# Token shift made in the copy out of PSUM, on ACT and DVE, in place of shift products on PE

### Which function is being tuned?

```python
def shift_token(t):
    t1, t2 = jnp.split(t, 2, axis=-1)
    t2 = jnp.pad(t2, ((0, 0), (1, 0), (0, 0)))[:, :-1]
    return jnp.concatenate([t1, t2], axis=-1)

def _layer(x, wqkv, qs, ksc, wo, lg, lb, w1, b1, w2, b2):
    h = shift_token(x)
    qkv = h @ wqkv
    q, k, v = jnp.split(qkv, 3, axis=-1)
    ...
    q, k = rotary_xpos(l2norm(q) * qs, l2norm(k) * ksc)
    o = local_attention(q, k, v)
    x = x + o @ wo
    h = shift_token(x)
    h = (h - mu) / jnp.sqrt(var + 1e-05) * lg + lb
    a, g = jnp.split(h @ w1 + b1, 2, axis=-1)
    return x + (a * jax.nn.gelu(g, approximate=False)) @ w2 + b2

# whole, 16 samples of 256 tokens, 128 features
x = x + _layernorm(_L0_attn_ref(_layernorm(x), ...))
x = x + _layernorm(_L0_ffn_ref(_layernorm(x), ...))   # two _layer
```

### Which lines change?

In layer attention the tile's h is transposed whole. Out of PSUM, ACT copies the first 64 features (partitions 0 to 63) to the same columns of `xTs`, and DVE the last 64 to columns one further on. `xTs` has one column more, and its column 0 is preset to zero on GpSimd. The projections of a tile wait for ACT's copy of that tile and for DVE's copies of it and of the tile before it in the sample. DVE has one step more for each stream and layer, and the lists of turns are new for all engines. The shift products of the feed-forward half stay.

```diff
--- before.py
+++ after.py
@@ -35,7 +35,7 @@
 WARM_UPS = 4
 FILLERS = 10
 STREAMS = SAMPLES_PER_CORE * TILES
-PRESETS = 3 + 2 * STREAMS + SAMPLES_PER_CORE * (1 + DEPTH)
+PRESETS = 3 + 2 * STREAMS + SAMPLES_PER_CORE * (1 + 2 * DEPTH)
 
 
 def shape_constants():
@@ -155,7 +155,7 @@
         kT1 = per_sample("first_kT", [P, TOK])
         v1 = per_sample("first_v", [P, TILES, DH + 1])
         p1 = per_stream(lambda i: sb(f"p1_{i}", [P, TILES, 2, PAIRS, P]))
-        xTs = per_sample_layer("xTs", [P, TOK])
+        xTs = per_sample_layer("xTs", [P, TOK + 1])
         kT = per_sample_layer("kT", [P, PAIRS, TOK])
         v8 = per_sample_layer("v8_", [P, TILES, HEADS, DH + 1])
         vm = per_sample_layer("vm", [P, HEADS, DH + 1])
@@ -188,6 +188,7 @@
         y_ready = signal("normed_ready")
         xT_ps = signal("xT_or_shifted_half_in_psum")
         xT_sb = signal("xT_in_sbuf")
+        xT_late = signal("shifted_half_of_xT_in_sbuf")
         qkv_ps = signal("qkv_in_psum")
         sq_ready = signal("squares_ready")
         kv_sb = signal("v_in_sbuf")
@@ -325,6 +326,7 @@
                 pool.memset(v1[s][:, :, DH], 1.0).then_inc(s_init, 1)
                 for l in range(DEPTH):
                     pool.memset(v8[s][l][:, :, :, DH], 1.0).then_inc(s_init, 1)
+                    pool.memset(xTs[s][l][:, 0:1], 0.0).then_inc(s_init, 1)
             pool.wait_ge(s_init, PRESETS)
 
             def parts(i):
@@ -441,7 +443,7 @@
                             act.activation(identw[half(e), :], ident[half(e), half(e)], copy).then_inc(s_wb, 1)
                     yield
                     act.wait_ge(xT_ps[i], 2 + 3 * l)
-                    act.activation(xTs[s][l][:, cols(t)], A[:, 0:P], copy).then_inc(xT_sb[i], 1)
+                    act.activation(xTs[s][l][half(0), cols(t)], A[half(0), 0:P], copy).then_inc(xT_sb[i], 1)
                     for part, bank in ((K, A), (Q, B)):
                         yield
                         act.wait_ge(qkv_ps[i], qkv_at(l, part))
@@ -624,6 +626,9 @@
                     if l == 0 and i == 0:
                         yield
                         fill_rotary_tables()
+                    yield
+                    dve.wait_ge(xT_ps[i], 2 + 3 * l)
+                    dve.tensor_copy(xTs[s][l][half(1), 1 + t * P:1 + (t + 1) * P], A[half(1), 0:P]).then_inc(xT_late[i], 1)
                     for part, bank in ((K, A), (Q, B)):
                         yield
                         rotary_products(part, bank)
@@ -769,15 +774,12 @@
                                   start=True, stop=True).then_inc(qkv_ps[i], 1)
 
                     yield
+                    pe.wait_ge(h_ready[i], 1 + 2 * l)
+                    transposes(A, h[i][l][:, :]).then_inc(xT_ps[i], 1)
+                    yield
+                    pe.wait_ge(xT_sb[i], 2 + 2 * l)
                     for before in range(t + 1):
-                        pe.wait_ge(h_ready[s * TILES + before], 1 + 2 * l)
-                    pe.transpose(A[half(0), 0:P], h[i][l][:, half(0)], ident[:, :])
-                    ins = pe.matmul(A[half(1), 0:P], h[i][l][:, half(1)], shift[:, :], start=True, stop=(t == 0))
-                    if t:
-                        ins = pe.matmul(A[half(1), 0:1], h[i - 1][l][:, half(1)], corner[:, 0:1], start=False, stop=True)
-                    ins.then_inc(xT_ps[i], 1)
-                    yield
-                    pe.wait_ge(xT_sb[i], 2 + 2 * l)
+                        pe.wait_ge(xT_late[s * TILES + before], 1 + l)
                     if l == 0:
                         pe.wait_ge(s_lv, 16 * LAYER_LOADS)
                     project(A, K)
@@ -887,22 +889,22 @@
 
 TURNS = {
     "sync": (
-        "13311023"
+        "13130231"
     ),
     "gpsimd": (
-        "10230012132300001121122233330123011001012223233301230123"
+        "10320101223000031112122323330210300222201111333320312031"
     ),
     "scalar": (
-        "0010310123122001123012201233302013323001001210030201221031000110203213122113301132322212233330330020"
-        "13111010211322203331020122301103203132220000123311133010122232303322331203012011012223333"
+        "0102101031232001123010122301323032323000110210001102132000320310022132332311011232221122333120333000"
+        "20222031011120220010322112333221301132213221320233000330011211331133033223122003003133111"
     ),
     "vector": (
-        "0123001122303100200131232130230001122101023321103320213030121013001121031232031022213233010321223320"
-        "031312230130203102121233310100212012013332323"
+        "0123010122330101012010321032001020231113203022323330112200303121221200003102220200321311021312221133"
+        "33131223330031123023220310302131322010203203301113131"
     ),
     "tensor": (
-        "4444444404410312320101201201301203231232330011023020103120102103210231031031221210332031231031032102"
-        "13232120323103201021320321301301202130323021203120312312301323"
+        "4444044410212344430101201012013013232321230301012020032310012301230213010322120132123210320203012132"
+        "32100123132123032310213212303023012103213023230131301032310131"
     ),
 }
```

More of the change, by code:

```diff
@@ L771, in layer_attention @@
                     yield
-                    for before in range(t + 1):
-                        pe.wait_ge(h_ready[s * TILES + before], 1 + 2 * l)
-                    pe.transpose(A[half(0), 0:P], h[i][l][:, half(0)], ident[:, :])
-                    ins = pe.matmul(A[half(1), 0:P], h[i][l][:, half(1)], shift[:, :], start=True, stop=(t == 0))
-                    if t:
-                        ins = pe.matmul(A[half(1), 0:1], h[i - 1][l][:, half(1)], corner[:, 0:1], start=False, stop=True)
-                    ins.then_inc(xT_ps[i], 1)
+                    pe.wait_ge(h_ready[i], 1 + 2 * l)
+                    transposes(A, h[i][l][:, :]).then_inc(xT_ps[i], 1)
                     yield
                     pe.wait_ge(xT_sb[i], 2 + 2 * l)
+                    for before in range(t + 1):
+                        pe.wait_ge(xT_late[s * TILES + before], 1 + l)
                     if l == 0:
```

### What did one profiled run look like?

How to read it: one execution, slowest core, us unless ns; L and a number is a source line. 1 busy time by engine, 2 the same in 40 slices (tenths; PEclk the granted TensorE clock), 3 DMA queues, 4 the chain that set the end, 5 groups by cost and what they waited for, 6 DMA issues and landing times.

```text
span 142.1 us, 3745 instructions; the slowest of 8 cores (141.0 to 142.1 us)
## 1 busy us (share of the span) xinstructions
PE 131.0 (92%) x1452; PEld 95.9 (67%) x1452; DVE 100.4 (71%) x308; ACT 91.6 (64%) x251; POOL 51.8 (36%) x81
## 2 busy tenths in 40 slices
PE   7998899999877889999999899999998999999990
PEld 2754349677643345678899895766575888987980
DVE  0576714269999999988484647999998363666993
ACT  3066993474023377999979633697699999564620
POOL 6060000011134598959211003619999300112032
PEclk9999999999999999999999999999999999999999
DMA  4747999100000000300300000000000510000011
GB/s 57 216 85 169 266 249 217 43 5 7 0 0 0 0 0 5 75 2 5 75 5 2 5 0 0 0 0 2 5 0 0 128 31 0 5 0 0 2 37 37
DMA packets 8050, 6.15 MB, mean 43 GB/s; under 512 B 3125, under 2 KB 6753, under 8 KB 8033
## 3 DMA queue, kind: packets, MB, share of 16 engines
q1 hardware_dynamic: 7745, 5.66, 16.4%
q10 hardware_dynamic: 288, 0.26, 1.2%
HBM read 4.60 MB, written 0.26 MB: 34 GB/s over the span
## 4 chain that ended last, share of the span: by engine, by line
PE 36%; DVE 23%; ACT 16%; POOL 15%; issue 8%; POOLq 1%; DVEq 0%
PE ps L710 8%; POOL ta L354 7%; POOL ta L344 6%; ACT ta L471 5%; PE ps L688 5%; PE ps L715 4%; DVE st L531 4%; ACT tc L477 3%; PE ps L833 3%; PE ps L754 3%; PE ps L742 3%; PE ps L768 3%; DVE mv L532 3%; DVE hid L659 2%; PE ps L814 2%
## 5 line engine op out<-in xcount | busy, mean ns | idle before, releaser
L333 POOL TENSOR_TENSOR rstd<-arg,halfpow 128x1 f32<-128x1 f32 x24 | 13.2, 555 | 77.2 <-DVE arg L535 48.1
L768 PE MATMUL ps<-wqkv_s,xTs 128*128 128x512 f32 x48 | 23.6, 608 | 0.7 <-ACT xTs L444 0.7
L344 POOL TENSOR_TENSOR ta<-ta,tb 128x512 f32<-128x512 f32 x16 | 20.3, 1278 | 2.7 <-DVE tb L616 2.7
L354 POOL TENSOR_TENSOR ta<-ta,rn 128x512 f32<-128x512 f32 x16 | 16.5, 1044 | 7.4 <-ACT rn L398 6.5
L471 ACT ACTIVATE ta<-ps,nmax 128x128 f32<-128x128 f32 x64 | 18.1, 410 | 0.9 <-DVE nmax L635 0.8
L710 PE MATMUL ps<-ident,ta 128*128 128x128 f32 x84 | 13.1, 282 | 2.2 <-POOL ta L354 1.3
L710 PEld LDWEIGHTS ps<-ident,ta 128*128 128x128 f32 x84 | 9.2, 140 | 8.6 <-POOL ta L354 4.3
L635 DVE TENSOR_REDUCE nmax<-ps 128x4 f32<-128x512 f32 x16 | 10.7, 685 | 4.8 <-PE ps L814 4.8
L768 PEld LDWEIGHTS ps<-wqkv_s,xTs 128*128 128x128 f32 x48 | 8.0, 189 | 6.5 <-issue 5.3
L862 PE MATMUL ps<-xT,w_s 128*128 128x128 f32 (+1 forms) x96 | 11.8, 276 | 0.0
L448 ACT ACTIVATE tc<-ps 128x512 f32<-128x512 f32 x16 | 9.5, 596 | 3.4 <-PE ps L768 3.4
(11 more groups left out here) (102 smaller groups left out, 273.7 us busy)
## 6 DMA issues: line engine op xcount, KB each, us to landing
wqkv_s<-in_L_ffn_wqkv_dram SPq DMA_DIRECT2D x2, 768.0 KB, 12.0
vm<-v SPq DMA_DIRECT2D x8, 130.0 KB, 2.4
w_s<-in_L_ffn_w_dram SPq DMA_DIRECT2D x1, 682.0 KB
wo_s<-in_L_ffn_wo_dram SPq DMA_DIRECT2D x1, 512.0 KB, 15.3
xin<-in_L_attn_x_dram SPq DMA_DIRECT2D x4, 64.0 KB, 4.0
wq_s<-in_L_attn_Wq_dram ACTq DMA_DIRECT2D x1, 256.0 KB, 4.0
wout_s<-in_L_attn_Wout_dram SPq DMA_DIRECT2D x1, 256.0 KB, 4.0
rot<-in_rot_dram SPq DMA_DIRECT2D x1, 256.0 KB, 6.0
```

The lines of the kernel that those rows point to most:

```text
L333: pool.tensor_tensor(rstd[i][:, :], arg[i][:, :], halfpow[:, :], ALU.pow).then_inc(rstd_ready[i], 1)
L344: pool.tensor_tensor(t1[i][:, this], t1[i][:, this], t2[i][:, this], ALU.add).then_inc(qk_rot[i], 1)
L354: pool.tensor_tensor(x, x, rn[i][:, heads_of[part]].unsqueeze(2).broadcast_to([P, HEADS, DH]), ALU.mult).then_inc(rot_n[i], 1)
L768: pe.matmul(bank, xTs[s][l][:, cols(t)], wqkv_s[l][:, columns[part]], start=True, stop=True).then_inc(qkv_ps[i], 1)
```

### How long did it take before?

| what | value |
|---|---|
| time, three runs | 143.8, 144.08, 146.19 us; median 144.08 |
| profiled execution | 143.81 us; span of the slowest core 142.1 us, of all cores 141.0 to 142.1 |
| busy | PE 131.0 us (92%), PE weight loads 95.9, DVE 100.4 (71%), ACT 91.6 (64%), POOL 51.8 (36%) |
| chain that ended last | PE 36%, DVE 23%, ACT 16%, POOL 15%, issue 8% |
| granted TensorE clock | 0.992 to 1.0 on the eight cores |

### What was predicted before the run?

The prediction took PE to bound most of the kernel, with DVE also full where layer attention begins. From 144.1 us it took 1.2 us, some 0.7 net from the work and 0.5 from the new order: 142.9 us, range 139.8 to 146.0.

### Did it help?

Slower: a run takes 10.1% more time than it did.

The kernel after took 158.44 us (four executions, 158.15 to 158.7) against 144.02 us before (143.8 to 146.19): a ratio of 1.1014, 95% interval 1.0988 to 1.1039. It is slower by 10%, and the forecast of 142.9 us with a range of 139.8 to 146.0 missed.

The account below looks back on a forecast made before the run.

Parts of the forecast that it names:

- the term for the new order of the turns: Whole kernel: the new order acts on waits everywhere; given 0.5 us of gain since PE's order follows shorter steps.
- The rival named as strongest: Layer starts: PE idles for copies behind DVE work, four times 1.0 us, about 146.9 us; slower by over 2% given 0.14.
- PE's saving: Layer attention: four second tiles at 0.49 us and four first tiles at 0.3 us, about 3.2 us less on PE.
- DVE's addition: Starts of layers: eight 64x128 copies from PSUM, at most 0.28 us each, about 2.2 us, where DVE is full.
- ACT's copies: Copies in layer attention: they keep their columns and so, by estimate, their time.
- The piece of DVE work: DVE work ahead of the copies the projections wait for: pieces of 0.68 us.
- 0.7 us of net gain by the shares of the chain: Chain that ended last: PE's 36% of 3.2 us wins 1.2, DVE's 23% of 2.2 us loses 0.5.

### Why was the prediction wrong?

- **The main cause.** The kernel after is slower because the new order of the steps in its first 15 us makes TensorE's granted clock fall from 1.00 to 0.81 at about 12 us on at least one pair of cores, in every execution, and it stays there to the end. With nothing but that early order taken over, the kernel before took 158.25 us instead of 143.93 and its clock fell in 6 of 6 executions; with nothing but that early order put back, the kernel after took 144.34 us, 1.002 times the time of the kernel before (0.9986 to 1.0055), and fell in 2 of 10, as the kernel before on the same chip does in 3 of 13. The cores of one execution show the price: 156.3 to 156.7 us at a clock near 0.825, 140.5 and 141.1 us at 1.000.
- **The step that failed** is the term for the new order of the turns: the prediction said that no row prices it, and gave it 0.5 us of gain. It cost some 14 us (158.25 against 143.93 us with its first 15 us alone). The sum has no term for the clock: it was shown as 0.992 to 1.0 on all cores, and the prediction took it to stay without saying so. The rival named as strongest, 146.9 us from projections that wait for a copy queued behind DVE work, was another mechanism, and even its time is far below the 158.44 us measured.
- **What the fall agrees with.** The level, 0.81 or about 1.95 GHz, and that it holds are what the Trainium skill, TensorE: Matmul & The Clock Gate, tells of the peak-current limiter in Part 1; by that rule the trace agrees on the level and on its holding (0.81 from 12 us to the end). The page speaks of the whole die, while 98 pairs fell early in these runs and never a core without its pair, with the other pair of the die often at 1.00. That current is the reason is the page's statement; no run here measured it.
- **What in the early order does it** is only partly known. With the new early order PE was busy 4.00 of the 4 us from 8 to 12 us on all 24 cores of three profiled executions (the kernel after, and the kernel before with the whole new order or with its first 15 us alone), and DVE 2.5 to 3.5; 8 of these cores kept their clock. Of the kernel before, which kept its clock on all eight, two cores were at 4.00 as well, and a core of the kernel after with the dummy products moved back fell at 3.28. So how full PE is there decides nothing on one core. Closing PE's pause with the three late dummy products is not it: without them there the kernel after fell in 5 of 5 executions (159.44 us), with them there the kernel before fell in none of 5. DVE's order is not enough to undo it either (4 of 4 fell with it put back, 159.66 us). With the order of PE, ACT and GpSimd put back, 6 of 6 executions still fell (159.28 us), but only 11 of 24 pairs; on that chip the kernel before has 9 of 28, so how much of the cause lies there stays open.
- **The kernel before falls at times too.** It fell early in 1 of 7, 3 of 13 and 5 of 7 executions on three further chips, and by its times (143.8 to 146.19 us) in none of 4 on the first. On the last of the three its median was 158.93 us; the kernel after was not run there, but it would hardly look slower. So the 10% are the difference between a kernel that falls at times and one that fell in all 4 of its executions.
- **The terms of the work.** PE's saving was forecast as 3.2 us and was smaller: between one core before and one core after whose clock held, 131.0 and 128.3 us busy, it is 2.7, but by the mean of the eight cores before (130.5 us) and of the four after whose clock stayed at 0.98 or more (128.6 us) it is 1.9. DVE's addition was forecast as at most 2.2 us, by a bound of 0.28 us for a copy; a copy took 0.296 us, 2.4 us for eight, and DVE's busy time rose by 2.9. ACT's copies, forecast to keep their time, went from 0.278 to 0.265 us. The piece of DVE work that the prediction gives as 0.68 us stands in its row as 0.69, which changes nothing.
- **The gain from them was overrated.** Forecast were 0.7 us of net gain by the shares of the chain. With the early order put back and all the rest of the change left in, the ratio is 1.002, and cores at a clock above 0.99 took 141.8 us against 141.7 before. PE's saved time became waiting: ahead of the K, Q and V projections it stood idle 3.1 us instead of 0.7, most of it until a DVE step of the rotary products or ACT's copy was done. The shift in the copies has a part in this wait: with the new lists it was 0.9 us without the shift and 1.9 us with it, on cores at a clock near 0.825, and no run tells more exactly. Cores of the kernel after that kept their clock took 140.6 us by their median (against 141.7 before), and those of the kernel before with the early order alone 141.0 us. So most of the 1.1 us that such cores gain seems to come with the very order that costs the clock; the three figures are of different chips, so this is not shown strictly.
- **The wait forecast as a risk is real in another order.** It was that PE idles while a projection waits for a copy queued behind DVE work. With the shift in the copies and the old lists, one DVE copy stood behind 2.9 us of norm work, PE idled 3.57 us and its clock went to 0.50 within that time; the median was 153.79 us against 149.29 of the kernel before on the same chip. With the new lists the longest wait ahead of a projection was 0.87 us on core 3, and the profile puts it down to a DVE step of the rotary products.

### What carries over to other kernels?

Read the granted clock of every core before any busy time, and of several executions on more than one chip: a kernel whose clock is 1.00 in one profile can fall in other executions and on other chips, and here a mere reordering of its opening made it fall for the whole run. A change that takes work from PE is to be judged by what PE waits for next: here DVE was full in the same stretch, and the saved PE time turned into idle time. When a change of the work and a new order come together, take them apart first: here the first 15 us of the order were worth 10%, and all the rest of the change nothing.

### What did the hardware show that was not expected?

- A third clock level, 0.81, reached at about 12 us and held to the end of a 157 us execution, also through stretches where PE was busy less (14.05 of 16 us from 40 to 56 us on core 6).
- It comes by pairs of cores, 98 early fallen pairs and no single core, and how often it comes differed from chip to chip: 2 of 28, 3 of 52 and 9 of 28 pairs for the same kernel.
- On one chip the kernel before had a pair of cores at a mean clock of 0.923 to 0.947 in five of seven executions, with times of 147.06 to 149.73 us. None of these was profiled, so when their clock fell, and to what level, isn't known.
- A separate fall, to 0.50, came with the old lists while PE stood idle for 3.57 us: on core 0 the clock went near 43.4 us, and was still 0.50 at 52 us.
